# The second matmul group of an attention step, issued whole or in two halves of 256 queries

### Which function is being tuned?

```
x = x + 0.5 * ffn(layernorm(x))                 # x: (4, 1024, 128) float32; hidden size 384, gate, silu, up, down
qkv = layernorm(x) @ qkv_w.T + qkv_b            # 16 heads of 8
scores = einsum('bnhd,bmhd->bhnm', q, k) / sqrt(8)
attn = softmax(scores)
x = x + (einsum('bhnm,bmhd->bnhd', attn, v) @ out_w.T + out_b)
x = x + 0.5 * ffn(layernorm(x))
```

### What does the change do?

The group `pv` becomes two calls, each with the four heads and 256 of the 512 queries (`UQ` is 512). Part 0 is issued between the second and the third pair of scores, part 1 where the whole group stood. The count of columns stays; the matmul instructions of the group, and the weight loads with them, go from 4 to 8 a step. In the first step of all, the filling matmul is halved in the same way.

```diff
                           start=True, stop=True).then_inc(s_ready, 1)
 
 
-            def pv(u, g, c, s):
-                pe.wait_ge(exp_done, GH * (STEPS * u + s + 1))
-                if s == 0:
-                    if past(u):
+            def pv(u, g, c, s, part):
+
+                if part == 0:
+                    pe.wait_ge(exp_done, GH * (STEPS * u + s + 1))
+                    if s == 0 and past(u):
                         pe.wait_ge(o_copied, u)
+                cols = slice(part * UQ // 2, (part + 1) * UQ // 2)
                 for h in range(GH):
-                    mm = pe.matmul(ps_o[VW * h:VW * h + DH + 1, :], v_all[:, g // BG * KT + s, g % BG * GH + h, :],
-                                   probs[:, s % 2, h, :],
-                                   start=(s == 0), stop=(s == STEPS - 1))
-                mm.then_inc(pv_done, 1)
+                    mm = pe.matmul(ps_o[VW * h:VW * h + DH + 1, cols], v_all[:, g // BG * KT + s, g % BG * GH + h, :],
+                                   probs[:, s % 2, h, cols],
+                                   start=(s == 0 and part == 0), stop=(s == STEPS - 1 and part == 1))
+                if part == 1:
+                    mm.then_inc(pv_done, 1)
+
+            def pv_behind(u, g, c, s, part):
+
+                if s > 0:
+                    pv(u, g, c, s - 1, part)
+                elif u > 0:
+                    pv(u - 1, (u - 1) // 2, c, STEPS - 1, part)
+                else:
+                    fill(BLK // 2)
 
 
             def transpose_o(w):
@@ -976,18 +988,13 @@
                         for k, (j, kh) in enumerate(((0, 0), (0, 1), (1, 0), (1, 1))):
                             rows_max(j, kh)
                             scores_b(u, c, half, s, k)
+                            if k == 1:
+                                pv_behind(u, g, c, s, 0)
                         if s == M_STEP and u != LAST:
                             transpose_max(u + 1, 1 - half)
                         if z in PROJ_STEPS:
                             transpose_att(PROJ_STEPS.index(z))
-                        if s > 0:
-                            pv(u, g, c, s - 1)
-                        elif half == 1:
-                            pv(u - 1, g, c, STEPS - 1)
-                        elif u > 0:
-                            pv(u - 1, g - 1, c, STEPS - 1)
-                        else:
-                            fill(BLK)
+                        pv_behind(u, g, c, s, 1)
                         if s == O_STEP and u > 0:
                             transpose_o(u - 1)
                         if z is not None and z - 1 in PROJ_STEPS:
@@ -997,7 +1004,8 @@
 
             for g in range(GROUPS):
                 group(g, g % NBUF)
-            pv(2 * GROUPS - 1, GROUPS - 1, 1, STEPS - 1)
+            for part in range(2):
+                pv(2 * GROUPS - 1, GROUPS - 1, 1, STEPS - 1, part)
 
 
             def second_hidden(n, c):
```

### What does the profiler show before the change?

One profiled execution on the slowest core, in us unless ns is written; L12 is line 12 of the kernel. 1 busy time (PEld: TensorE's weight loads), 2 busy tenths in 40 slices (PEclk: granted clock), 3 DMA queues, 4 the chain that ended last, 5 costly groups with the idle time before them and its releaser, 6 DMA issues.

```text
span 980.3 us, 13763 instructions
## 1 busy us (share of the span) xinstructions
PE 948.5 (97%) x5174; PEld 398.6 (41%) x5174; DVE 740.0 (75%) x944; ACT 615.9 (63%) x1157; POOL 64.2 (7%) x108
## 2 busy tenths in 40 slices
PE   6999999999999999999999999999999999989998
PEld 4665543333333333333333333333333333334665
DVE  4446765558888888888888888888888888825443
ACT  2344234547777777777777777777777777754321
POOL 4643300000000000000000000000000000001100
PEclk8999965559999999999999999999999999979999
DMA  5045220102010201011010101020110100000011
GB/s 135 22 137 164 87 108 23 22 1 45 2 44 1 44 3 45 15 31 33 12 44 2 45 1 44 2 45 6 40 25 20 44 2 2 2 1 1 22 33 32
DMA packets 16844, 34.07 MB, mean 35 GB/s; under 512 B 3068, under 2 KB 10236, under 8 KB 14732
## 3 DMA queue, kind: packets, MB, share of 16 engines
q1 hardware_dynamic: 16060, 32.88, 12.5%
q10 hardware_dynamic: 720, 0.33, 0.1%
HBM read 19.79 MB, written 12.58 MB: 33 GB/s over the span
## 4 chain that ended last, share of the span: by engine, by line
PE 92%; ACT 4%; DVE 2%; DMA 1%; issue 1%; SPq 0%; DVEq 0%
PE ps_o L876 27%; PE ps_a L847 27%; PE ps_b L865 14%; PE ps_o L764 4%; ACT probs L483 4%; PE ps_m L865 3%; PE ps_a L751 3%; PE ps_a L755 3%; PE ps_m L891 2%; PE ps_b L770 1%; PE ps_b L751 1%; PE ps_b L755 1%; DMA x<-x_in 1%; PE ps_m L747 1%; PE ps_a L953 1%; PE ps_o L775 1%
## 5 line engine op out<-in xcount | busy, mean ns | idle before, releaser
L578 DVE TENSOR_REDUCE nmax<-ps_a 128x1 f32<-128x1024 f32 x512 | 605.7, 1218 | 82.2 <-PE ps_a L847 79.1
L483 ACT ACTIVATE probs<-ps_b 128x512 f32<-128x512 f32 x803 | 447.6, 602 | 192.0 <-PE ps_b L865 181.0
L865 PE MATMUL ps_b<-q_stack,k_stack 35*128 35x512 f32 x803 | 362.5, 491 | 13.0 <-ACT probs L483 9.9
L847 PE MATMUL ps_a<-k_stack,q_stack 33*128 33x512 f32 x1024 | 369.1, 468 | 2.4 <-DVE nmax L578 2.4
L876 PE MATMUL ps_o<-probs,v_all 128*9 128x512 f32 x2048 | 284.8, 630 | 0.0
L847 PEld LDWEIGHTS ps_a<-k_stack,q_stack 33*128 33x128 f32 x1024 | 170.4, 195 | 274.0 <-DVE nmax L578 220.3
L865 PEld LDWEIGHTS ps_b<-q_stack,k_stack 35*128 35x128 f32 x803 | 142.1, 193 | 102.2 <-ACT probs L483 94.7
L483 ACT ACTIVATE probs<-ps_m 128x512 f32<-128x512 f32 x221 | 133.4, 604 | 23.2 <-PE ps_m L865 18.7
L865 PE MATMUL ps_m<-q_stack,k_stack 35*128 35x512 f32 x221 | 104.7, 474 | 0.5 <-ACT probs L483 0.5
L356 POOL TENSOR_SCALAR ln_b<-ln_a 128x4 f32<-128x4 f32 (+2 forms) x13 | 3.4, 260 | 852.7 <-DVE ln_a L529 852.7
L876 PEld LDWEIGHTS ps_o<-probs,v_all 128*9 128x9 f32 x2048 | 30.7, 89 | 61.2 <-issue 29.1
(11 more groups left out here) (67 smaller groups left out, 426.2 us busy)
## 6 DMA issues: line engine op xcount, KB each, us to landing
q_stack<-q_halves_scratch SPq DMA_DIRECT2D x64, 128.0 KB
k_stack<-k_halves_scratch SPq DMA_DIRECT2D x64, 128.0 KB
k_halves_scratch<-parts SPq DMA_DIRECT2D x12, 512.0 KB, 3.8
q_halves_scratch<-parts SPq DMA_DIRECT2D x16, 256.0 KB, 2.5
q_stack<-m_rows SPq DMA_DIRECT2D x128, 4.0 KB
out<-x SPq DMA_DIRECT2D x8, 256.0 KB, 2.3
x<-x_in SPq DMA_DIRECT2D x2, 256.0 KB, 6.1
w_qkv<-wqkv_t ACTq DMA_DIRECT2D x1, 192.0 KB, 3.2
```

The source lines that it names most:

```text
L483: act.activation(probs[:, s % 2, h, :], score_banks[scores[u, s, k][0]][:, :], ACT.Exp, scale=SCALE_QK).then_inc(exp_done, 1)
L578: dve.tensor_reduce(nmax[:, half, j, a, t:t + 1], (bank or ps_a[j])[:, :, :], AX.XY, ALU.max, negate=True).then_inc(max_done, 1)
L847: mm = pe.matmul((bank or ps_a[j])[:, kh, :], q_stack[rows, c, half, a, q0:q0 + P], k_stack[rows, c, a, kh * 512:(kh + 1) * 512], start=Tr ...
L865: pe.matmul(score_banks[bank][:, :], k_stack[rows, c, a, s * P:(s + 1) * P], q_stack[rows, c, half, a, :], start=True, stop=True).then_inc ...
```

### What were the times without the change?

| | before |
|---|---|
| median of 3 runs | 973.26 us (972.18 to 986.43) |
| profiled execution, its own time | 982.08 us |
| its span | 980.3 us |
| PE busy | 948.5 us (97%) |
| DVE busy | 740.0 us (75%) |
| ACT busy | 615.9 us (63%) |
| chain that ended last | PE 92%, ACT 4%, DVE 2%, DMA 1% |
| of it `pv` (L876), `scores_a` (L847), `scores_b` (L865) | 27%, 27%, 17% |

### Did it help?

Change in run time: +39.2%.

| | before | after |
|---|---|---|
| median | 972.72 us (965.28 to 986.43, 4 runs) | 1352.3 us (1342.93 to 1353.26, 4 runs) |
| ratio | | 1.392, 95% interval 1.381 to 1.403 |
| profiled execution, span | 982.08 us, 980.3 us | 1353.26 us, 1351.5 us |
| mean granted clock of TensorE | 0.946 | 0.579 |
| PE, DVE, ACT busy | 97%, 75%, 63% | 99%, 56%, 47% |

In 24 executions in all the kernel before took 965.28 to 1,036.91 us, and the ratios to it are taken from its fast runs.

The account below looks back on a forecast made before the run. VectorE's two maxima a step, 2.36 us, were to become the limit. Its idle time, 2.4 us a unit, allowed 75 us over 32 units; 60%, 45 us, was counted, giving 928 us, range 905 to 957.

Parts of the forecast that it names:

- a step of TensorE of 2.24 us: In the attention: two pairs of scores and two half groups a step, 2 x 0.57 + 2 x 0.55 us.
- half a group 0.55 us: In the attention's probabilities: half the group's time by columns, plus 0.12 us of exposed weight loads, 0.55 us.
- 2.36 us of VectorE's maxima: In an attention step: two maxima of 1.18 us each on VectorE, 2.36 us in all.
- the other side: The whole kernel ending slower instead of faster; strongest way about 1,010 us, chance of slower 0.07.
- a dearer half (0.80 us): Rival: half a group costs its loads, records and layout change, step 2.74 us, about 1,010 us; chance of slower 0.07.
- 0.2 us lost at the added change: Milder rival at the step's added switch: step 2.4 to 2.6 us, gain 10 to 30 us; no separate chance.
- The mechanism of the gain: In the attention: ScalarE and VectorE work while TensorE multiplies probabilities, so later scores find banks free; at most 75 us.
- the 0.57 us for two pairs: In the attention: time of two pairs of scores on TensorE, read from 501.75 to 502.32 us.
- the new limit: In the attention: VectorE's two maxima, 2.36 us a step, were to set the pace instead of TensorE.
- 60% of VectorE's idle time: Over the attention's 32 units: 45 us counted as won, of at most 75 us.

### Why was the prediction wrong?

**The cause.** The split kernel ran its attention with TensorE at 1.2 GHz instead of 2.4 GHz: granted clock 0.50 from 140 us to 1,250 us, where the kernel before is back at 1.00 by 220 us. Both kernels lose the clock, at 131 and 133 us, in the stage ahead of the attention, in which TensorE waits up to 1.09 us at a time for VectorE's maxima. With one group a step, or its halves side by side, it came back inside the attention in every profiled run; with half groups apart it did not in 1,100 us. Nor is that the chance of one run: the four executions of the split kernel have mean clocks of 0.579 to 0.586, those of the kernel before 0.875 to 0.969. With 12 filling matmuls (nothing reads their results) put ahead of the attention, and the change as it is, the clock was 1.00 from 150 us on and the kernel took 913.9 us, against 967.2 us for whole groups with the same fills. So the loss of 380 us is the clock. The count agrees: a unit of 35.2 us (31 units from 189.4 to 1,279.9 us in the trace) in place of 22.6 us makes 403 us over 32 units, less the 31 us that the low clock costs the kernel before (some 87 us at 0.356 us per us), 372 us.

**The step that failed: pricing the attention by rows at the full clock alone.** The forecast was 928 us, 45 us less than before, from a step of TensorE of 2.24 us (two pairs of scores 0.57 us and half a group 0.55 us, twice) under 2.36 us of VectorE's maxima. These prices come from a stretch around 504 us, where the clock is 1.00, and were used for all 32 units. The clock row of the profile shows the clock at half when the attention begins, and the kernel before gets it back from inside the attention. That the new order might not get it back was among none of the ways in which the time could end on the other side; those were a dearer half (0.80 us) and 0.2 us lost at the added change. Measured, the clock stayed at 0.50 and the step took 4.24 us; at the full clock a half takes 0.55 us, as forecast.

**The mechanism of the gain held at the forecast's clock, one price did not.** Half a group between the pairs was to leave ScalarE and VectorE time, so that the third and fourth pair find their banks free. With the clock up they do. Lines, 300 to 800 us, the weight loads of `scores_b` in the kernel before, then the same and the maxima in the split kernel with fills:

```profile
L865 PEld LDWEIGHTS ps_b<-q_stack,k_stack 35*128 35x128 f32 x552 | 93.3, 184 | 62.7 <-ACT probs L483 60.1
```

```profile
L578 DVE TENSOR_REDUCE nmax<-ps_a 128x1 f32<-128x1024 f32 x380 | 455.6, 1218 | 17.7 <-PE ps_a L847 14.6
...
L865 PEld LDWEIGHTS ps_b<-q_stack,k_stack 35*128 35x128 f32 x592 | 101.7, 184 | 8.6 <-ACT probs L483 8.6
```

The loads' idle time put down to exponentials falls from 60.1 to 8.6 us, VectorE's idle time ahead of its maxima from 37.5 to 17.7 us. The price that was wrong is the 0.57 us for two pairs: it was read from two pairs with another pair behind them, and two pairs with half a group behind them take 0.66 us. So TensorE's step is 2.42 us and not 2.24, a little over the 2.36 us of maxima; VectorE, named as the new limit, runs seven maxima without a gap and is busy 95% of the time, but TensorE is busy 99% and sets the pace of a plain step as much. The gain was put at 45 us, 60% of VectorE's idle time; with the clock up in both kernels it is 53 us, of which 48 us are the shorter unit (21.10 us against 22.61). That the two lie so close is in part luck, since the 60% was a guess. And it is not the kernel that was forecast at 928 us.

**Which part of the change it is.** With both halves behind the fourth pair the kernel took 967.6 us and the clock rises at about 185 us. With the whole group in the middle it took 1,047.5 us and the clock rises at about 294 us. These are one execution each. Only the two together, half a group behind every second pair, keep it down. TensorE then goes twice in a step from scores to probabilities and back, and not once. At the low clock the plain step grows by this from 4.04 to 4.24 us for the same columns, and a whole unit from 34.6 to 35.3 us. In the kernel before, at the low clock:

```profile
162.97 0.79 PE L847 MATMUL ps_a<-k_stack,q_stack 33*128 33x512 f32 x1
...
165.18 1.89 PE L876 MATMUL ps_o<-probs,v_all 128*9 128x512 f32 x8
...
167.01 0.79 PE L847 MATMUL ps_a<-k_stack,q_stack 33*128 33x512 f32 x1
```

Four pairs take 2.21 us there and the group 1.83 us; with halves it is 2 x 1.15 and 2 x 0.97 us. Whether these 0.20 us are what withholds the rise stays open: no run varied them alone. Shown is that a pattern which holds the full clock cannot bring it up: in one kernel with halves, then whole groups, then halves, the first halves ran at 0.50 for 280 us and the last at 1.00.

The Trainium skill, "TensorE: Matmul & The Clock Gate", Part 1, tells of the two levels, 1.2 and 2.4 GHz, with the low one as the default that activity releases; the stretches at 0.50 and 1.00 agree. The same page of the Trainium skill, in its table "Why this matters for your kernels", asks for a TensorE that is kept busy without a break. The kernel after shows PE busy for 900.00 of 900.00 us between 300 and 1,200 us and stays at 0.50; the kernel before shows it busy for 60.00 of 60.00 us at 0.50 and rises 10 us later. First the kernel after, then the kernel before (us, then busy us and instructions of PE, PEld, DVE, ACT, POOL, then the granted clock, DMA share, GB/s):

```profile
300.00:1200.00 900.00, 900.00 (x5026) 276.05 (x5022) 523.38 (x510) 457.65 (x842) 0.00 (x0) 0.50 0.07 15
```

```profile
150.00:210.00 60.00, 60.00 (x236) 23.12 (x234) 34.48 (x34) 30.11 (x58) 0.00 (x0) 0.50 0.08 19
```

Here the measurement decides: 900 us of a TensorE that the trace shows as busy, with modelled ends of matmuls, did not bring the clock up, and the busy share does not tell the two kernels apart.

### What carries over to other kernels?

Before pricing a new order on TensorE, look at the granted clock with which its stage is entered, and ask whether the new order can raise it, not only whether it is fast at the full clock. Where TensorE waits ahead of a stage, some matmuls without a gap at its start are cheap insurance: 12 fills, some 12 us, turned 1,352 us into 914 us here. With whole groups the same fills paid for themselves and no more (967.2 us, 0.996 of the kernel before, interval 0.991 to 1.002). A change that makes one whole stage much longer, here a unit of 35.2 us where 22.6 stood, should first be read in the clock row, then tried again at the other level before it is given up.

### What was not expected of the hardware?

- The clock that a stream of matmuls holds depended on the clock that it was entered with: the same halved steps ran at 0.50 for 1,100 us when entered low, and at 1.00 through 650 us (150 to 800 us) when entered high.
- When the clock rises is not fixed: from its fall at about 130 us to about 185, 220, 294 and 325 us in four kernels that begin with one change a step. Two of these (220 and 325 us) have the same first eight units but for one filling matmul. The four runs of the kernel with whole groups up to unit 8 spread over 45 us, the shortest at a mean clock of 0.963 and the longest at 0.899; the kernel before went from 965.43 us at 0.969 to 1,036.91 us at 0.875.
- Splitting a group of matmuls without moving it was free: 16 records took 1.89 us at the low clock, as 8 did, the step stayed at 4.03 us, and a unit at the full clock at 22.6 us.
